# Gated slot attention with slots as weights, compact columns and row tiles, early table loads, gates by tanh

## What was changed

The slots become the weights (64 wide, two heads in two column tiles) and the masked products the moving side, cut to the 64 columns of tokens in second halves. The decayed slots are turned once per level and serve both passes; the sum of the first pass is kept turned and added back on TensorE to the own contributions, which are now an elementwise product. The second pass takes compact queries of 64 columns, two row tiles of 64 slots. The first two levels are merged by copies on ScalarE. One-column calls load the tables of Silu, Exp and Gelu ahead of their use, and the gates are (1 + tanh(d/2))/2 in place of exponentials, a sum and a reciprocal.

Of the longer removed stretches only the first lines are shown; they stand in the kernel above.

```diff
-        def masked_products(engine, i):
-            l = ORDER[i]
+        def masked_columns(engine, l):
             reached(engine, "at_second")
-            engine.wait_ge(st("am_clear"), 1)
-            if i >= 2:
...
+            if l >= 3:
+                engine.wait_ge(st("out_ready"), l - 1)
+            engine.tensor_tensor(AM[:, l % 2].rearrange("p g (k w) -> p g k w", w=S >> (l + 1)), halves_of(AT, l, 1),
+                                 pick_of(l), ALU.mult).then_inc(mark(f"am_{l}") if l <= POOL_MASKS else st("am_dve"), 1)
+        def queries_of(engine, l):
             if l >= 2:
                 engine.wait_ge(st("b_psum"), l - 1)
-            r, w = slice(64 * j, 64 * j + 64), S >> (l + 1)
-            engine.tensor_tensor(qpair[r, l % 2, :, j, :].rearrange("p q (k w) -> p q k w", w=w),
...
+            engine.tensor_tensor(QC[:, l % 2].rearrange("p q (k w) -> p q k w", w=S >> (l + 1)),
+                                 halves_of(FT[:, :, l, :], l, 1), halves_of(qvT, l, 1), ALU.mult)\
+                .then_inc(st("qc_ready"), 1)
...
             pool.wait_ge(st("pv_done"), ITEMS)
-            pool.wait_ge(ln_done, 2)
-            pool.memset(AM.rearrange("p s g t -> p (s g t)")[:, 2 * B * S:], 0.0).then_inc(st("am_clear"), 1)
...
+            pool.wait_ge(st("qk_ready"), 2)
+            pool.tensor_tensor(qk[:, :], qT[:, :], kT[:, :], ALU.mult).then_inc(mark("qk_prod"), 1)
+            pool.memset(accT[:, :, 0:64], 0.0).then_inc(mark("acc_clear"), 1)
+            for l in range(1, POOL_MASKS + 1):
+                masked_columns(pool, l)
+            reached(pool, "sg_s")
+            pool.tensor_tensor(own.rearrange("p (g m) -> p g m", m=M), sg_s.rearrange("p (g m) -> p g m", m=M),
+                               att.unsqueeze(2).broadcast_to([P, B * HG, M]), ALU.mult).then_inc(mark("own_ready"), 1)
+            pool.wait_ge(st("z_ready"), 2)
+            pool.memset(Bt, 0.0).then_inc(mark("bt_clear"), 1)
+            reached(pool, "slot_exp_1")
+            reached(pool, "tok_open_1")
+            pool.tensor_tensor(own[:, :], fb[:, :], sg_s[:, :], ALU.mult).then_inc(mark("slot_ps"), 1)
             reached(pool, "gms")
...
-            for i, (kind, a, c) in enumerate(DECAYS):
-                act.wait_ge(st("decay_psum"), i + 1)
...
+            def level_decays(l):
+                for b in range(B):
+                    act.wait_ge(st("decay_psum"), 2 * l + b + 1)
+                    act.activation(Fl[:, l, b, :], PS[:, TOKEN_BANKS[b], :], ACT.Exp).then_inc(st("decay_ready"), 1)
+            level_decays(0)
+            for l in range(LEVELS):
+                if l + 1 < LEVELS:
+                    level_decays(l + 1)
+                for b in range(B):
+                    act.wait_ge(st("ft_psum"), 2 * l + b + 1)
+                    act.activation(FT[:, 4 * b:4 * b + 4, l, :], PS[:, TURNED_BANKS[b], :].rearrange("p (q t) -> p q t", q=4),
+                                   ACT.Copy).then_inc(st("ft_ready"), 1)
+            for b in range(B):
+                reached(act, f"slot_sub_{b}")
+                act.activation(fb[:, b * SLOTS:(b + 1) * SLOTS], lf[:, b * SLOTS:(b + 1) * SLOTS], ACT.Exp)\
+                    .then_inc(mark(f"slot_exp_{b}"), 1)
+            for b in range(B):
+                reached(act, f"qvT_psum_{b}")
                 act.activation(qvT[:, 4 * b:4 * b + 4, :].rearrange("p g t -> p (g t)"), PS[:, 6 + b, :], ACT.Copy)\
-                    .then_inc(st("qvT_ready"), 1)
+                    .then_inc(mark(f"qvT_{b}"), 1)
+            reached(act, "bt_clear")
+            for l in range(2):
+                act.wait_ge(st("b_psum"), l + 1)
+                for n in range(1 << l):
+                    w = S >> (l + 1)
+                    s = slice(2 * w * n, 2 * w * n + w)
+                    act.activation(Bt[s, :, 2 * w * n + w:2 * w * (n + 1)],
+                                   PS[s, 2 * l:2 * l + 2, :].rearrange("p a (q k w) -> p (a q) k w", q=8, w=w)[:, :, n, :],
+                                   ACT.Copy).then_inc(mark(f"b_copied_{l + n}"), 1)
...
+            reached(act, "slot_ps")
             for g in range(B * HG):
-                act.activation(Y[:, 1, g * M:(g + 1) * M], Y[:, 0, g * M:(g + 1) * M], ACT.Copy,
+                act.activation(fa[:, g * M:(g + 1) * M], own[:, g * M:(g + 1) * M], ACT.Copy,
                                accum_out=ssum[:, 16 + g:17 + g]).then_inc(st("slot_sums"), 1)
+            act.activation(table_col, eps_col, ACT.Silu)
...
+            def gate_tanh(k):
+                act.wait_ge(st("gsub"), k + 1)
+                act.activation(gex[:, :, 0], gsum[:, :], ACT.Tanh, scale=0.5).then_inc(st("gexp"), 1)
             for e in range(EP0):
                 act.wait_ge(st("up0"), e + 1)
                 act.activation(sa0[:, e, :], PS[:, UP0_BANKS[e % 2], 0:256], ACT.Silu).then_inc(st("silu0"), 1)
+                if e == 0:
+                    gate_tanh(0)
                 if e >= 1:
                     key_step(2 + e)
+            act.activation(table_col, eps_col, ACT.Exp)
...
+            act.activation(table_col, eps_col, ACT.Gelu_apprx_tanh)
             xT_copy(6)
-            act.wait_ge(st("gsub"), 2)
-            act.activation(gex[:, :, :], gt_[:, :, :], ACT.Exp).then_inc(st("gexp"), 1)
             for e in range(E1 + 1):
+                if e == 1:
+                    gate_tanh(1)
...
             pe.wait_ge(st("qblk"), 1)
+            reached(pe, "qk_prod")
+            for b in range(B):
+                mm = pe.matmul(PS[:, 6, 256 + b * HG:256 + (b + 1) * HG], qk[:, b * P:(b + 1) * P], hsel, start=True, stop=True)
+            mm.then_inc(mark("att_psum"), 1)
             for b in range(B):
                 for i in range(4):
                     r = slice(32 * i, 32 * i + 32)
...
             keep_busy(7, 15)
             reached(pe, "lf_ready")
-            def decay(i):
...
+            def tokens(l):
+                for b in range(B):
+                    if l:
+                        pe.wait_ge(st("decay_ready"), 2 * l - 1 + b)
+                    pe.matmul(PS[:, TOKEN_BANKS[b], :], seg[:, l * P:(l + 1) * P], lf[:, b * SLOTS:(b + 1) * SLOTS],
                               start=True, stop=True).then_inc(st("decay_psum"), 1)
-                else:
-                    r, n = c * 4, 4 - c
...
+            def level_turned(l):
+                pe.wait_ge(st("z_ready"), l + 1)
+                for b in range(B):
+                    if l:
+                        pe.wait_ge(st("ft_ready"), 2 * l - 1 + b)
+                    for i in range(4):
+                        q = 4 * b + i
+                        mm = pe.transpose(PS[:, TURNED_BANKS[b], i * P:(i + 1) * P], X[:, l % 2, q * P:(q + 1) * P], ident)
+                    mm.then_inc(st("ft_psum"), 1)
+            def level_out(l):
+                if l > POOL_MASKS:
+                    pe.wait_ge(st("am_dve"), l - POOL_MASKS)
+                elif l:
+                    reached(pe, f"am_{l}")
+                if l >= 2:
+                    pe.wait_ge(st("out_used"), l - 1)
+                r = slice(0, 64 if l == 0 else P)
+                for q in range(8):
+                    if l == LEVELS - 1 and q == 4:
+                        pe.wait_ge(st("out_used"), l)
+                    for j in range(2):
+                        g = 2 * q + j
+                        mm = pe.matmul(PS[64 * j:64 * j + 64, out_bank(l, q // 4), q * 64:(q + 1) * 64],
+                                       X[r, l % 2, g * M:(g + 1) * M], AM[:, l % 2, g, :] if l else AT[r, g, 64:P],
+                                       start=True, stop=True, skip_group_check=True, tile_position=(0, 64 * j))
+                    if q == 7 or (q == 3 and l == LEVELS - 1):
+                        mm.then_inc(st("out_ready"), 1)
+            tokens(0)
+            tokens(1)
+            for l in range(LEVELS):
+                level_turned(l)
+                level_out(l)
+                if l + 2 < LEVELS:
+                    tokens(l + 2)
+                if l == 1:
+                    reached(pe, "own_ready")
+                    for b in range(B):
+                        pe.matmul(PS[:, 2 + b, :], ident, own[:, b * SLOTS:(b + 1) * SLOTS], start=True, stop=False,
+                                  skip_group_check=True).then_inc(mark(f"tok_open_{b}"), 1)
+            for b in range(B):
+                reached(pe, f"acc_{b}")
+                for i in range(4):
+                    mm = pe.matmul(PS[:, 2 + b, i * P:(i + 1) * P], accT[:, 4 * b + i, :], ident, start=False, stop=True,
+                                   skip_group_check=True)
+                mm.then_inc(mark(f"tok_psum_{b}"), 1)
+            pe.wait_ge(st("decay_ready"), 2 * LEVELS)
             for b in range(B):
                 keep_busy(7, 5 - 3 * b)
-                pe.wait_ge(st("slot_exp"), b + 1)
+                reached(pe, f"slot_exp_{b}")
                 for g in range(4 * b, 4 * b + 4):
```

(143 more changed lines are left out.)

121 lines of the change are left out of this document (12 added, 109 removed).

## What the kernel has to compute

```
f = x @ Wf1 @ Wf2;  log_f = log_sigmoid(f);  s = 1 - exp(log_f)        # [.., H, M]
def step1(hk, t):
    hk = hk * exp(g_t)[:, :, None, :] + k_t[..., :, None] * s_t[..., None, :]
    ok = einsum('bhk,bhkm->bhm', q_t, hk)
...
qv = softmax(ok, axis=-1)
def step2(hv, t):
    hv = hv * exp(g_t)[..., :, None] + s_t[..., :, None] * v_t[..., None, :]
    ov = einsum('bhm,bhmv->bhv', qv_t, hv)
...
out = rms_norm(ov * sigmoid(gate)) @ Wo
...
logits = x @ router; keep the two largest of 8; gates = softmax over the two
y = sum_e gate_e * (silu(x @ w1_e) * (x @ w3_e)) @ w2_e                # first mixture
y = sum_e gate_e * gelu(x @ Wfc_e + b_e) @ Wproj_e                     # second mixture
```

## The kernel as it stood

| what | value |
|---|---|
| time, median of 3 | 572.14 us (570.94 to 573.0) |
| the profiled execution's own time, its span | 573.94 us, 571.8 us |
| granted TensorE clock, mean | 0.984 |
| busy of the span: TensorE, VectorE, ScalarE, GpSimd | 89%, 62%, 55%, 24% |
| first output matmul of the first pass (L1200) starts | 184.33 us |
| last turned slot weights copied (L759) | 234.59 us |
| value matmuls of the second pass (L1236) start | 260.25 us |
| TensorE, VectorE busy from 170 to 260 us | 80.85 us, 64.67 us |
| table loads of ScalarE | 14, 1.28 us each |

### Its profile

The page is one execution under the profiler, slowest core; times in us unless marked ns, Lnnn a source line. Parts: engine busy times, 40 slices in busy tenths (PEclk is TensorE's granted clock), DMA queues, the critical chain, the costliest instruction groups (busy, mean ns, idle before and its releaser), DMA issues. The chain is left out here.

```text
span 571.8 us, 11571 instructions
## 1 busy us (share of the span) xinstructions
PE 510.2 (89%) x4563; PEld 316.4 (55%) x4574; DVE 353.7 (62%) x885; ACT 312.9 (55%) x604; POOL 136.5 (24%) x128
## 2 busy tenths in 40 slices
PE   5898899999898999889899789999997999878897
PEld 2642444444544779575555335575542567535697
DVE  4866888887036568875766775545766554573412
ACT  3866877777638332621665654445873545053542
POOL 4302820001031130553355600004770000010000
PEclk9999999999999999987899999999998999999999
DMA  8455456100000000000000000000000000340000
GB/s 328 91 118 123 96 94 226 67 3 2 3 1 1 0 2 1 1 1 1 0 1 1 0 1 2 1 2 1 0 2 0 1 2 2 136 214 1 1 2 9
DMA packets 4369, 21.97 MB, mean 38 GB/s; under 512 B 1086, under 2 KB 1606, under 8 KB 3286
## 3 DMA queue, kind: packets, MB, share of 16 engines
q1 hardware_dynamic: 4156, 20.72, 12.3%
q0 software_dynamic: 160, 0.52, 0.4%
HBM read 14.29 MB, written 0.13 MB: 25 GB/s over the span
## 5 line engine op out<-in xcount | busy, mean ns | idle before, releaser
L1666 DVE CUSTOM_DVE_ANT_0 mask<-PS,maskq 128x512 bf16<-128x512 f32 x128 | 83.0, 688 | 20.7 <-PE PS L1016 16.9
L710 ACT ACTIVATE mask<-PS 128x512 f32<-128x512 f32 x128 | 74.3, 596 | 20.0 <-PE PS L1056 15.5
L601 POOL TENSOR_TENSOR tiny<-tiny,halves 128x8 f32<-128x8 f32 x34 | 55.7, 1638 | 94.5 <-DVE tiny L1822 94.4
L1945 DVE CUSTOM_DVE_ANT_0 R<-PS,mask 128x512 f32<-128x512 f32 (+1 forms) x60 | 33.8, 608 | 29.0 <-PE PS L1337 28.8
L1337 PE MATMUL PS<-R 64*128 64x512 f32 (+1 forms) x160 | 40.6, 593 | 3.8 <-DVE tiny L1945 3.6
L782 ACT ACTIVATE R<-PS 128x512 f32<-128x512 f32 x34 | 20.3, 597 | 38.4 <-PE PS L1254 36.7
L1072 PE MATMUL PS<-mask,R 128*9 128x128 f32 x1024 | 40.7, 274 | 0.0
L1364 PE MATMUL PS<-R 128*64 128x128 f32 x544 | 38.5, 280 | 0.1
L1364 PEld LDWEIGHTS PS<-R 128*64 128x64 f32 x544 | 28.9, 136 | 17.3 <-ACT R L834 7.9
L838 ACT ACTIVATE R<-R,tiny 128x2176 f32<-128x2176 f32 x12 | 25.2, 2101 | 23.6 <-DVE tiny L1952 23.6
L518 POOL TENSOR_TENSOR tiny<-tiny,halves 128x2 f32<-128x2 f32 x10 | 7.3, 728 | 124.0 <-DVE tiny L1581 124.0
(11 more groups left out here) (329 smaller groups left out, 998.5 us busy)
## 6 DMA issues: line engine op xcount, KB each, us to landing
R<-R SPq DMA_DIRECT2D x96, 64.0 KB
R<-in_w_dram SPq DMA_DIRECT2D x1, 4608.0 KB, 13.7
w<-in_w_dram SPq DMA_DIRECT2D x1, 2989.5 KB, 12.5
w_ctx<-in_ctxT_dram SPq DMA_DIRECT2D x4, 512.0 KB, 5.5
rows<-in_rows_dram SPq DMA_DIRECT2D x1, 996.0 KB, 10.5
c<-in_c_dram SPq DMA_DIRECT2D x1, 647.5 KB, 7.8
w<-in_c_dram SPq DMA_DIRECT2D x1, 576.0 KB, 8.6
R<-R POOLq DMA_DIRECT2D x2, 256.0 KB, 6.0
```

What stands on the lines that cost most here:

```text
L601: pool.tensor_tensor(rnk1[:, n % 2, :], ssk1[:, n % 2, :], halves[:, 0:8], ALU.pow).then_inc(st("krn"), 1)
L710: act.activation(PT0[:, i % 3, :], PS[:, P2_BANKS[i % 3], :], ACT.Exp).then_inc(st("exp0"), 1)
L1666: v.tensor_tensor_reduce(junk[:, i % 2, :], PS[:, P1_BANKS[i % 3], :], maskq[:, c * 512:(c + 1) * 512], 1.0, LOWEST, ALU.add, ALU.max, mx0 ...
L1945: v.tensor_tensor_reduce(SC[m % 6][:, k * 512:k * 512 + n], PS[:, 2 * (u % 2) + j, 0:n], mask1[:, pair // PAIRS1, k * 512:k * 512 + n], 1. ...
```

## On the chip

Change in run time: -4.0%.

| what | before | after |
|---|---|---|
| time, median of 4 | 572.57 us | 549.43 us (548.26 to 551.51) |
| ratio to before | | 0.960, 95% interval 0.956 to 0.964 |
| profiled execution, its span | 573.94 us, 571.8 us | 549.2 us, 547.3 us |
| TensorE, VectorE, ScalarE, GpSimd busy | 510.2, 353.7, 312.9, 136.5 us | 489.1, 337.2, 311.5, 116.2 us |
| table loads of ScalarE | 14 | 12 |

The account below looks back on a forecast made before the run. The prediction took the change to act on one chain, about 172 to 260 us, with TensorE pacing the first pass and waits filling the second: 572.1 - 12 - 6.5 - 2.5 = 551 us, 8 times in 10 between 545 and 560.

Parts of the forecast that it names:

- 12 had been forecast: First pass of the gated attention: seven levels save 13 us, less start-up and turn back, other parts shorter; net 12 us.
- forecast at 4.7 us: One level of the first pass: 1.8 us of output matmuls, the decays and 0.9 us of transposes, down from 6.64 us.
- the prediction put 1.8: First pass, a level's 32 output matmuls: 1.8 us at half the columns of an existing shape taking 71 ns each.
- VectorE would need about 4 us: First pass, per level: VectorE's share falls to about 4 us through half-width products, so TensorE still sets the pace.
- a lump for the start, an opening matmul and a final turn together: First pass: start-up, an opening matmul and the final turn back come off the 13 us saved, without separate sizes.
- forecast to lose 6.5 us: Second pass, turned slot weights to value matmuls: 25.6 us becomes 19 us with compact queries on one engine.
- the row tiles cost as much as the matmuls of before: Second pass: the 32 row-tiled matmuls should run about as long as before, where a level cost TensorE 1.9 us.
- milder rival: Second pass: row tiles that do not overlap would make the kernel 562 us; no separate chance given.
- The end of the pass was bound as forecast: Second pass: VectorE's seven queries and five merges take some 12 us; ScalarE's 32 slot sums end near 17 us.
- Half a microsecond at the first mixture by an early table: First gates: loading tables early gives half a microsecond, unless Tanh forces loads of its own.
- the 2 us at the second: First Gelu: table loads of 1.28 us stand in front of it; loading early gives about 2 us.
- The way to a slower kernel: Rebuilt stage: TensorE drops to 1.2 GHz, its roughly 45 us doubles, kernel near 595 us; slower at all 0.03.

## Afterwards

### Why the prediction was right, and where its terms were off

**The main cause.** The kernel went from 572.57 to 549.43 us above all because TensorE's work in the first pass of the gated attention shrank: a level fell from 6.64 to 3.87 us, its 32 output records (a record is one line of the trace; each fp32 matmul has two) from 3.68 to 1.15 us, with TensorE nearly without a gap in both. That the shape of these matmuls sets the pace was shown twice. With both heads' slots as 128 wide weights again, and nothing else changed, the level took 6.16 us and the kernel 571.99 us; with 128 moving columns in place of 64 it took 4.69 us, the kernel 555.87 us. The first pass gave 14.2 of the 24.5 us between the profiled spans, where 12 had been forecast.

**A level was forecast at 4.7 us.** The mechanism held, the size was off: the kernel already ran such weights with 128 moving columns at 71 ns a record, half of that is 1.14 us for the 32 records of a level, and the prediction put 1.8 without a reason; they took 1.15 us, since at 64 wide weights, 64 moving columns and two column tiles a record comes every 36 ns. The forecast that VectorE would need about 4 us held (3.88 us), and that means that the two engines are now equally full. VectorE had been busy for 4.90 us of a level before, so the level could not have come to 3.87 us by TensorE's outputs alone; no run tried this half of the change by itself.

**The start of the pass was not priced by itself.** The prediction took off a lump for the start, an opening matmul and a final turn together. In fact the first outputs began at 187.45 us, where they had begun at 184.33. Two of VectorE's operations there took 2.09 and 3.03 us while GpSimd worked on its masked products and its own-contribution product, against 0.69 and 1.28 us with GpSimd kept quiet. The Trainium skill, page "SBUF — State Buffer", section "Who interferes with whom", says that a VectorE instruction with two inputs in SBUF contends with a GpSimd instruction that reads SBUF; these traces agree for the two-input operation (1.28 to 3.03 us), and the operation with one input, 0.69 to 2.09 us, was held up as well. TensorE waited 2.48 us, and in the profiled run its clock was then 0.55 from 187 to 193 us. In another kernel with the same first pass the clock stayed up there, and the pass needed 2.9 us less. So of the 7 x 0.83 = 5.8 us that the levels gave beyond their forecast, only 2.2 us were left at the end of the pass. With GpSimd kept quiet at the start the value matmuls came 5.4 us earlier, and still the kernel took 549.02 us: the stretches behind them took 5.2 us more at a lower clock.

**The second pass was forecast to lose 6.5 us, and lost 6.9.** The forecast had compact queries on VectorE alone take away waits. Timeline by timeline, the first matmul comes 3.5 us sooner after the last slot weights are copied (1.7 against 5.2 us), the waits between the matmuls are 2.2 us shorter, the matmuls themselves are 1.7 us shorter, and the end is 0.4 us longer. With half of the compact queries on GpSimd again, TensorE waited 1.99 us at the third level, the pass took 27.2 us in place of 18.7 and the kernel 559.91 us; most of that loss was the clock, 15.56 us in place of 9.2 for the same 160 records. So the shorter waits are owed to the queries leaving GpSimd. The sooner start is not shown to be: with half of the queries on GpSimd it came only 0.3 us later. In the kernel before, GpSimd's first query took 4.78 us beside VectorE's products for the decayed slots, which are now made in the first pass; that is the likelier cause, and no run tried it. Of the 1.7 us, about 1.5 are luck: the matmuls of before ran at a clock of 0.55 from 246 to 249 us.

That the row tiles cost as much as the matmuls of before was right (1.84 against 1.9 us a level), because two of them overlap: without row tiles the kernel took 579.16 us. The prediction's milder rival had put tiles that do not overlap at 562 us; records of twice the time at full clock account for about 12 us, close to its 11, but they ran at 1.2 GHz, which made another 20. The end of the pass was bound as forecast, by ScalarE's slot sums (0.60 us of waiting) and the last merge.

**Half a microsecond at the first mixture by an early table was the step that failed, and the 2 us at the second were too many.** On the kernel before, the tables and the tanh gates alone measured 573.15 us beside 573.76 us, ratio 0.999 (0.995 to 1.003), and the stretch from the value matmuls to the first mixture's merge stayed at 32.3 us. The 2.1 us that this stretch lost with the whole change are the clock's: it took 32.3, 32.3, 32.2, 33.7 and 33.9 us in five kernels that had it at 0.84, 0.84, 0.84, 0.85 and 0.80, with and without the early tables, and 30.2 to 30.3 us in three that had it at 0.94. The mean clock does not give the length to a microsecond, as 32.3 and 33.7 us at nearly the same mean show; in the latter the value matmuls themselves were slow, 5.58 us in place of 3.75. At the second mixture the first Gelu did start 1.8 us sooner after the copy of its input (1.62 against 3.40 us), but only 1.3 us reached the end, with and without the rebuilt attention. Tanh forced no table load of its own: there are 12 loads, not 14. The Trainium skill, page "ScalarE: Activation LUTs", section "What ACT_TABLE_LOAD costs", gives about 1283 ns for a load, as the trace has it (1.28 us), and a further 1380 ns of drain; no such second part shows here, as a load starts where the call before it ends (227.53 us) and the call behind it where the load ends (228.84 us, for a load from 227.54 to 228.82).

**The way to a slower kernel was real, in small.** The clock fell for some 7 us in the first pass and not over the whole rebuilt stage; in the kernel without row tiles it did fall over nearly the whole second pass, and that kernel took 579.16 us beside the 573.76 us of the one before. That the sum of 551 us came so close to 549.43 is in part luck. The levels gave 5.8 us more than their term and the start took 3.6 of them back, 2.9 by the clock; the early tables gave 1.3 us where 2.5 were forecast; and of the 24.5 us between the two profiled executions about 3.6 (2.1 behind the attention, 1.5 in the second pass) are a clock that nobody had counted.

### What to carry to other kernels

When TensorE has no gap in a loop, look at the shape of its records: weights of half the width on two column tiles, with the moving side still 64 columns, took this loop's outputs from 3.68 to 1.15 us, and the period fell until VectorE was as full. Then price the start of the loop by itself, with what GpSimd does at that time, and expect a stretch behind the change to move by some per cent with the clock alone (30.2 to 33.9 us here). To learn what a side change is worth, run it alone: the 2.1 us that seemed to be the early Silu table's were not its own.

### What the runs showed of the hardware

- A TensorE that is busy all the time can stay at 1.2 GHz: in the second pass without row tiles, 224 records of 128x128 weights with 64 moving columns took 45.78 us without a gap, and from 2.5 us after the first of them the granted clock was 0.50. In the first pass the same shape ran at full clock in most levels (3.68 us for 32), with 512-column matmuls between. What in the short columns holds the clock down was not tried.
- The clock does not follow from the wait before it alone: after the same wait of 1.03 us the second pass kept a clock of 1.00 with row tiles and fell to 0.50 without them; after a wait of 1.3 us the value matmuls had a clock of 1.00 for 3 us in the kernel after, and fell to 0.50 within 2 us with GpSimd kept quiet at the start of the first pass. In the first pass the clock fell after waits of 2.48, 2.48, 2.49 and 2.75 us in four kernels and stayed at 1.00 after one of 2.36 us in a fifth. What decides is not shown.
- 32 records with 64 wide weights and 64 moving columns on two column tiles take 1.15 us, 36 ns each; with 128 moving columns 1.97 us, 62 ns each; with 64x128 weights on two row tiles and 64 columns 1.84 us, 57 ns each; with 128x128 weights 3.68 us, 115 ns each. The Trainium skill, page "TensorE: Matmul & The Clock Gate", section "LDWEIGHTS (loading the stationary operand)", puts the cost of a weight load by its columns whatever its rows; by its formula 128 of them are an estimated 107 ns. The 115 ns of a record lie near it, and the 57 ns of a row-tiled record suggest that two loads of half the rows go on at once.
- VectorE was held up by GpSimd on different partitions too: VectorE's queries of 64x512 elements took up to 1.75 us while GpSimd made those of the other 64 partitions, and 2.46 us beside GpSimd's product of 128x1024 elements; the same operation on 128x512 elements has a median of 0.69 us with the queries on VectorE alone.
